# A two-layer hybrid network on one Trainium2 core: the causal attention's preparation in one stage by token tiles, and its probability transposes one step later

## What was changed

Two things are edited. The seven stages ahead of the causal attention become one stage, `rope_front`: all its loads are issued at its start, and each of 16 token tiles is projected, multiplied by the cosine and the sine straight out of PSUM, combined, transposed two tiles later and copied to its place; V and the band are copied by ACT, the band two blocks at a time with tiles 8 to 15 through one PSUM bank. In `attend`, used by both attentions, transposes, copies and products with V of pair p-1 stand where those of pair p stood, the probabilities have three buffers for two, ACT puts its copy between the two exponentials of a pair, and the steps that close a unit come one pair later.

```diff
+class Norm:
+    def __init__(self, nc, s, X, XN, XT, C, banks):
+        self.nc, self.X, self.XN, self.XT, self.C, self.banks = nc, X, XN, XT, C, banks
+        self.st, self.mv = s.sb("ln_stats", [P, NT, 6]), s.sb("ln_meanvar", [P, NT, 2])
+        self.var, self.rstd, self.mhalf = (s.sb(f"ln_{n}", [P, NT]) for n in ("var", "rstd", "mhalf"))
+        self.stats, self.mvs, self.vare, self.rst, self.xn, self.half, self.turned, self.copied = (
+            s.sem(f"ln_{n}") for n in ("stats", "mv", "vareps", "rstd", "xn", "half", "turned", "copied"))
+    def statistics(self, dve, b):
+        nc = self.nc
+        for t in range(b * TB, (b + 1) * TB):
+            nc.vector.bn_stats(self.st[:, t, :], self.X[:, t, :]).then_inc(self.stats, 1)
+        for t in range(b * TB, (b + 1) * TB):
+            dve.wait_ge(self.stats, t + 1)
+            nc.vector.bn_aggr(self.mv[:, t, :], self.st[:, t, :]).then_inc(self.mvs, 1)
+        own = slice(b * TB, (b + 1) * TB)
+        dve.wait_ge(self.mvs, (b + 1) * TB)
+        nc.vector.tensor_scalar_add(self.var[:, own], self.mv[:, own, 1], 1e-5).then_inc(self.vare, 1)
+    def scale(self, dve, b):
+        dve.wait_ge(self.rst, b + 1)
+        for t in range(b * TB, (b + 1) * TB):
+            self.nc.vector.tensor_scalar(self.XN[:, t, :], self.X[:, t, :], self.mv[:, t, 0:1], self.rstd[:, t:t + 1],
+                                         ALU.subtract, ALU.mult).then_inc(self.xn, 1)
+    def roots(self, pool):
+        self.nc.gpsimd.memset(self.mhalf[:, :], -0.5).then_inc(self.half, 1)
+        pool.wait_ge(self.half, 1)
+        for b in range(BATCH):
+            own = slice(b * TB, (b + 1) * TB)
+            pool.wait_ge(self.vare, b + 1)
+            self.nc.gpsimd.tensor_tensor(self.rstd[:, own], self.var[:, own], self.mhalf[:, own], ALU.pow).then_inc(self.rst, 1)
+    def turn(self, pe, b):
+        pe.wait_ge(self.xn, TB * (b + 1))
+        for k in range(KT):
+            if b > 0:
+                pe.wait_ge(self.copied, 2 * (b - 1) + k + 1)
+            for t in range(TB):
+                mm = self.nc.tensor.transpose(self.banks[k][:, t * P:(t + 1) * P],
+                                              self.XN[:, TB * b + t, k * P:(k + 1) * P], self.C.ident[:, :])
+            mm.then_inc(self.turned, 1)
+    def copy(self, act, b):
+        for k in range(KT):
+            act.wait_ge(self.turned, 2 * b + k + 1)
+            self.nc.scalar.copy(self.XT[:, k, b * SEQ:(b + 1) * SEQ], self.banks[k][:, :]).then_inc(self.copied, 1)
...
-def rotate(nc, name, QK, QR, cos_sin):
...
         return (place(p)[2] + 1) * P if causal else SEQ
     with Stage(nc, name) as s:
-        PR = [[s.sb(f"PR{i}{j}", [P, SEQ]) for j in range(2)] for i in range(2)]
+        PR = [[s.sb(f"PR{i}{j}", [P, SEQ]) for j in range(2)] for i in range(3)]
         PT = [[s.sb(f"PT{i}{j}", [P, SEQ]) for j in range(2)] for i in range(4)]
         NM, SUM = s.sb("NM", [P, 2, TB, SLOTS]), s.sb("SUM", [P, 2, TB, SLOTS])
         REC = s.sb("REC", [P, TB, SLOTS, DH])
...
                     if p >= 1:
                         pe.wait_ge(copied[j], p)
                     for k in range(width(p) // P):
-                        mm = nc.tensor.transpose(TP[j][:, k * P:(k + 1) * P], PR[p % 2][j][:, k * P:(k + 1) * P],
+                        mm = nc.tensor.transpose(TP[j][:, k * P:(k + 1) * P], PR[p % 3][j][:, k * P:(k + 1) * P],
                                                  C.ident[:, :])
                     mm.then_inc(turned[j], 1)
...
                                              C.ident[:, :])
                 mm.then_inc(rturned, 1)
             scores(0)
-            for p in range(PAIRS + 4):
+            for p in range(PAIRS + 5):
                 if p + 1 < PAIRS:
                     scores(p + 1)
-                if p >= UP and p % UP == 3:
+                if p >= UP and p % UP == 4:
                     turn_sums(p // UP - 1)
-                if p < PAIRS:
-                    if p >= UP and p % UP == 3:
-                        pe.wait_ge(shares, p // UP)
-                    transposes(p)
-                if p % 2 == 0 and 2 <= p <= PAIRS:
-                    values(p // 2 - 1)
+                    pe.wait_ge(shares, p // UP)
+                if 1 <= p <= PAIRS:
+                    transposes(p - 1)
+                if p % 2 == 1 and 3 <= p <= PAIRS + 1:
+                    values((p - 3) // 2)
         @blk.scalar
         def _(act):
-            def exp(p):
-                u, g, t, q0 = place(p)
-                for j in range(2):
+            def exp(p, j):
+                    u, g, t, q0 = place(p)
                     slot = (q0 + j) * NG + g
                     act.wait_ge(maxed, 2 * p + j + 1)
-                    if p >= 2:
-                        act.wait_ge(turned[j], p - 1)
-                    nc.scalar.activation(PR[p % 2][j][:, 0:width(p)], SC[p % 2][j][:, 0:width(p)], ACT.Exp,
+                    if p >= 3:
+                        act.wait_ge(turned[j], p - 2)
+                    nc.scalar.activation(PR[p % 3][j][:, 0:width(p)], SC[p % 2][j][:, 0:width(p)], ACT.Exp,
                                          bias=NM[:, u % 2, t, slot:slot + 1], scale=-1.0 if causal else 1.0,
                                          accum_out=SUM[:, u % 2, t, slot:slot + 1]).then_inc(exped, 1)
...
                 b, side = divmod(u, 2)
                 act.wait_ge(rturned, u + 1)
                 nc.scalar.copy(XT[:, side, b * SEQ:(b + 1) * SEQ], TP[0][:, :]).then_inc(shares, 1)
-            exp(0)
-            for p in range(PAIRS + 4):
+            exp(0, 0)
+            exp(0, 1)
+            for p in range(PAIRS + 5):
                 if p + 1 < PAIRS:
-                    exp(p + 1)
-                if p >= UP and p % UP == 3:
+                    exp(p + 1, 0)
+                if p >= UP and p % UP == 4:
                     share(p // UP - 1)
-                if p < PAIRS:
-                    copy(p)
-                if causal and p >= UP and p % UP == 1:
+                if 1 <= p <= PAIRS:
+                    copy(p - 1)
+                if p + 1 < PAIRS:
+                    exp(p + 1, 1)
+                if causal and p >= UP and p % UP == 2:
                     act.wait_ge(argd, p // UP)
                     nc.scalar.activation(EO[:, :, :], ARG[:, :, :], ACT.Exp).then_inc(offset, 1)
...
                 dve.wait_ge(ld, 16)
                 mask(0)
             maximum(0)
-            for p in range(PAIRS + 4):
+            for p in range(PAIRS + 5):
                 if causal and p % (2 * TB) == 2 and p // (2 * TB) + 1 < UNITS * NG:
                     mask(p // (2 * TB) + 1)
                 if p + 1 < PAIRS:
                     maximum(p + 1)
+                if p >= UP and p % UP == 4:
+                    divide(p // UP - 1)
+                if 1 <= p <= PAIRS:
+                    copy(p - 1)
+                if p >= UP and p % UP == 2 and causal:
+                    offset_argument(p // UP - 1)
                 if p >= UP and p % UP == 3:
-                    divide(p // UP - 1)
-                if p < PAIRS:
-                    copy(p)
-                if p >= UP and p % UP == 1 and causal:
-                    offset_argument(p // UP - 1)
-                if p >= UP and p % UP == 2:
                     invert(p // UP - 1)
-def negated_row(nc, name, row, dst):
...
                                  start=True, stop=True).then_inc(made, 1)
-def bias_band(nc, name, bias_rev, flip, row, band, heads):
...
+def rope_front(nc, name, X, XN, XT, QKT, band, noff, row, W, C):
+    heads = 32
     with Stage(nc, name) as s:
+        wqk, wv = s.sb("w_qk", [P, KT, 2 * DM]), s.sb("w_v", [P, KT, DM])
+        cs = s.sb("cos_sin", [P, TB, 2, 4])
+        PC, PS, Y = ([s.sb(f"{n}{i}", [P, 2 * DM]) for i in range(2)] for n in ("by_cos", "by_sin", "rotated"))
         r = s.sb("row", [heads, 3 * P])
-        rising = s.sb("rising", [P, heads, 2 * P])
-        fl = s.sb("flip", [P, P])
-        bank = [s.ps(f"bank{i}") for i in range(8)]
-        filled, ld, st, sk, made, copied = (s.sem(n) for n in (
-            "filled", "loaded", "stored", "rising_loaded", "made", "copied"))
+        rising, fl = s.sb("rising", [P, heads, 2 * P]), s.sb("flip", [P, P])
+        xp = [s.ps(f"xp{i}") for i in range(2)]
+        qkb, tb = [s.ps(f"qk_bank{i}") for i in range(2)], [s.ps(f"turn_bank{i}") for i in range(2)]
+        vb, bb = s.ps("v_bank"), s.ps("band_bank")
+        N = Norm(nc, s, X, XN, XT, C, xp)
+        (wl, csl, nl, rl, filled, st, sk, negated, qkm, vm, vc, mul, rot, turned, qkc, made, bc) = (s.sem(n) for n in (
+            "weights_loaded", "cos_loaded", "offset_loaded", "row_loaded", "filled", "row_stored", "rising_loaded", "negated",
+            "qk_made", "v_made", "v_copied", "products", "rotated", "turned", "qk_copied", "band_made", "band_copied"))
         blk = s.block()
-        @blk.vector
-        def _(dve):
```

(165 more changed lines are left out.)

## The computation

```python
x = x + _L0_attn_a_ref(_layernorm(x), ...)     # 8 heads, softmax without mask
x = x + _L0_ffn_ref(_layernorm(x), ...)
x = x + _L0_attn_b_ref(_layernorm(x), ...)     # 32 heads, causal
...

def _L0_attn_b_ref(hidden_states, Wq, Wk, Wv, Wo, learnable_bias, softmax_offset):
    H, D = 32, 8
    q, k, v = ((hidden_states @ W.T).reshape(B, S, H, D) for W in (Wq, Wk, Wv))
    q, k = _apply_rope(q, cos, sin), _apply_rope(k, cos, sin)   # x1*c - x2*s, x1*s + x2*c on halves of 4
    scores = einsum('bhid,bhjd->bhij', q, k) * D ** -0.5
    diag = i - j
    scores += where(0 <= diag < 128, learnable_bias[:, diag], 0)
    scores = where(diag >= 0, scores, -inf)
    m = maximum(max(scores, -1), softmax_offset)
    p = exp(scores - m)
    out = (p @ v) / (sum(p, -1) + exp(softmax_offset - m))
    return out.reshape(B, S, 256) @ Wo.T
```

## Where the time went without the edit

| | |
|---|---|
| time, median of 3 | 4826.66 us (4815.23 to 4828.56) |
| profiled execution | 4818.34 us, span 4816.6 us |
| busy share of the span | PE 86%, DVE 56%, ACT 47%, POOL 13% |
| granted TensorE clock, mean | 0.916 of full |

### Profiler output for the unedited kernel

How to read it: one execution, slowest core, us unless ns; L and a number is a source line. 1 busy time by engine, 2 the same in 40 slices (tenths; PEclk the granted TensorE clock), 3 DMA queues, 4 the chain that set the end, 5 groups by cost and what they waited for, 6 DMA issues and landing times. The chain is left out here.

```text
span 4816.6 us, 79776 instructions
## 1 busy us (share of the span) xinstructions
PE 4127.5 (86%) x27938; PEld 2744.5 (57%) x27938; DVE 2708.7 (56%) x7137; ACT 2249.6 (47%) x6159; POOL 631.5 (13%) x555
## 2 busy tenths in 40 slices
PE   5888848888879599986999999999999999977667
PEld 3555524444445366664666666666666666744344
DVE  3653346767652488875666655666566666432342
ACT  1541105656531266653655656555565555622111
POOL 0000000000000144441111111111111111111011
PEclk8878978989889699997999999999999999979879
DMA  2000010000000256654333223333223322221002
GB/s 69 1 1 24 9 41 1 2 2 2 2 16 13 76 200 212 212 190 88 82 82 82 77 72 81 82 82 74 70 80 82 79 72 75 51 85 60 11 31 77
DMA packets 402162, 318.92 MB, mean 66 GB/s; under 512 B 289200, under 2 KB 339056, under 8 KB 399728
## 3 DMA queue, kind: packets, MB, share of 16 engines
q1 hardware_dynamic: 398704, 305.53, 22.1%
q0 software_dynamic: 3072, 8.39, 0.5%
HBM read 195.94 MB, written 117.88 MB: 65 GB/s over the span
## 5 line engine op out<-in xcount | busy, mean ns | idle before, releaser
L2071 ACT ACTIVATE d_heads_VP<-d_heads_chain,d_GALL 128x128 f32<-128x128 f32 x512 | 187.8, 367 | 662.9 <-PE d_heads_chain L1973 661.3
L2217 DVE SCALAR_TENSOR_TENSOR d_heads_S<-d_heads_S,d_GALL,d_heads_chain 128x128 f32<-128x128 f32 x768 | 232.4, 344 | 436.6 <-PE d_heads_chain L1978 436.6
L582 ACT ACTIVATE b_heads_PR<-b_heads_sc,b_heads_NM 128x384 f32<-128x384 f32 (+3 forms) x512 | 265.6, 523 | 249.9 <-DVE b_heads_NM L647 249.6
L1681 DVE SCALAR_TENSOR_TENSOR d_front_CY<-d_front_proj,d_CW,d_front_CY 128x511 f32<-128x511 f32 (+2 forms) x384 | 274.0, 745 | 69.2 <-ACT d_front_CY L1599 64.7
L528 PE MATMUL b_heads_tp<-all_ident,b_heads_PR 128*128 128x128 f32 x1280 | 233.1, 303 | 80.2 <-ACT b_heads_PT L590 29.0
L1887 PE MATMUL d_heads_value<-all_XT,d_heads_WVZ 128*128 128x512 f32 x512 | 271.1, 612 | 29.4 <-DMA d_heads_WVZ<-w_d_qkvz 29.4
L2150 POOL TENSOR_TENSOR d_heads_RM<-d_heads_MS,d_heads_mhalf 128x4 f32<-128x4 f32 x128 | 130.4, 1019 | 1205.4 <-DVE d_heads_MS L2230 1205.4
L2195 DVE SCALAR_TENSOR_TENSOR d_heads_CY<-d_heads_value,d_CW,d_heads_CY 128x511 f32<-128x511 f32 (+2 forms) x384 | 284.4, 741 | 1.8
L1908 PE MATMUL d_heads_value<-d_heads_WVZ,all_XT 128*128 128x256 f32 x1024 | 273.3, 390 | 13.3 <-DVE d_heads_CY L2195 13.3
L528 PEld LDWEIGHTS b_heads_tp<-all_ident,b_heads_PR 128*128 128x128 f32 x1280 | 150.0, 151 | 232.1 <-ACT b_heads_PR L582 173.2
L2005 PE MATMUL d_heads_projected<-d_heads_WO,d_heads_OT 128*128 128x256 f32 x1024 | 274.6, 391 | 0.7 <-ACT d_heads_OT L2090 0.7
(11 more groups left out here) (316 smaller groups left out, 8935.2 us busy)
## 6 DMA issues: line engine op xcount, KB each, us to landing
d_kq<-d_front_KQ SPq DMA_DIRECT2D x64, 768.0 KB, 4.5
d_heads_KQ<-d_kq SPq DMA_DIRECT2D x64, 768.0 KB, 5.0
d_heads_GE<-d_gerows SPq DMA_DIRECT2D x128, 256.0 KB, 5.3
d_front_GR<-d_grows SPq DMA_DIRECT2D x32, 512.0 KB, 6.6
d_it<-d_front_LI SPq DMA_DIRECT2D x64, 256.0 KB, 2.1
d_l<-d_front_LI SPq DMA_DIRECT2D x64, 256.0 KB, 4.1
d_heads_ITB<-d_it SPq DMA_DIRECT2D x128, 128.0 KB, 2.7
d_heads_INV<-d_l SPq DMA_DIRECT2D x256, 32.0 KB
```

The lines of the kernel that those rows point to most:

```text
L582: nc.scalar.activation(PR[p % 2][j][:, 0:width(p)], SC[p % 2][j][:, 0:width(p)], ACT.Exp, bias=NM[:, u % 2, t, slot:slot + 1], scale=-1.0 ...
L1681: stt(y, FB[2 * (i % 2) + c][:, 0:SEQ - j], CW[:, n, 3 - j:4 - j], y, ALU.mult, ALU.add).then_inc(convstep if j < 3 else convs, 1)
L2217: stt(S[:, h, :], S[:, h, :], gate(i, GEL0 + h, c), R[h][:, HD:2 * HD], ALU.mult, ALU.add).then_inc(su, 1)
```

## On the chip

The kernel now needs 2.4% less time.

The changed kernel takes 4705.75 us (median of 4, 4702.51 to 4706.76) against 4821.14 us before: ratio 0.9762, 95% interval [0.9747, 0.9777], 115 us less. Its profiled execution took 4706.56 us with a span of 4704.8 us, 111.8 us shorter than the span before.

A forecast was written before the change was run, and what follows sets the result against it. No engine bounds the seven stages, only order; in causal attention DVE's 437 us are the floor, PE's 525 close behind. Gains 70 + 100 + 40 = 210 give about 4615 us, with new waits 4630; 8 in 10 between 4560 and 4720.

The forecast's parts named there:

- The forecast put 70 us on it: Seven stages ahead of the causal attention: overlapped in one stage, they go from 164 to 95 us, about 70 gained.
- The forecast wait of PE for ACT between two band blocks: New front: a tile's two band blocks share one bank, so PE waits for ACT's copy between them; no separate size.
- the terms of 100 and 40 us: Gains forecast from the new attention order: about 100 us in the causal attention, about 40 in the first attention.
- PE's 525 us of busy time, with DVE's 437 as the floor behind it: Causal attention, 624 us: DVE's 437 busy us are the floor, PE's 525 come close behind; 525 taken as its new time.
- the forecast of 195 us: First attention, 234 us with PE busy 205 at clock 0.80: PE nearer its limit, so 195 us, about 40 gained.
- the inversion still stops DVE and PE: End of each attention unit: the inversion was said to go on stopping DVE and PE; no size given.
- The mechanism of the order: Causal attention: transposes a pair later no longer hold PE until the newest exponential is done, so scores reach DVE earlier; 100 us.
- the named danger: Attention pairs: ACT's copy between exponentials waits for transposes, delaying the second; 0.5 us for 320 pairs, 160 lost, 4917 us; slower 0.04.

## Looking back

### Why the prediction was right about the front and too high for the attention

**Main cause.** The kernel became 115 us faster (ratio 0.9762 [0.9747, 0.9777]) mainly because the work ahead of the causal attention no longer runs as seven stages one after the other: with the one-stage front alone and the old attention, the kernel took 4742 us, ratio 0.9863 [0.9838, 0.9888], which is 66 us, and in the trace that stretch went from 163 to 91 us. The new attention order alone gave 4782 us, ratio 0.9937 [0.9916, 0.9958], which is 30 us. The forecast was 4630 us, 4560 to 4720; measured were 4706, near the slow end.

**The front: right in mechanism, and in size partly by luck.** The forecast put 70 us on it, from 164 to 95 us, since no engine was busy more than 82 us there and the rest was order and waiting for loads. It came to 91 us, 72 gained: PE's standstills of 37 us through the rotation, of 24 us for the band's rows and of 4 to 5 us for each weight are gone. The forecast wait of PE for ACT between two band blocks that share a bank exists and costs 6.1 us in all. Two terms missed and nearly cancel. PE's work, taken at 82 us, lasted 70, as the granted clock was 0.94 instead of 0.71; PE's standing still, for which the forecast left 13 us, came to 21, of which 8.9 us lie at the end, ahead of the first causal scores.

**The attention: the terms of 100 and 40 us were mis-sized; they measured 32 and 7.** The failed step is that PE's 525 us of busy time, with DVE's 437 as the floor behind it, were taken as the time to be reached, as if the order could remove every standstill of PE. In the steady pairs, at full clock, PE was busy 15.16 of 17.62 us for eight causal pairs. That left 2.5 us, 79 us over the 32 such groups, and the order took 1.64 of them (to 15.98 us), which is 52 us and not 100; in the changed kernel PE still waits 0.9 us a group for DVE's copy. For the first attention the forecast of 195 us lay below PE's own 205 busy us and gave no reason why these should shrink: the clock stayed at 0.80 and PE was busy 208 us. At full clock a pair of steps of 5.6 us became 5.2 us (2.8 to 2.6 us a pair), 13 us over 64 pairs and not 40.

**What the steady pairs gained was partly lost at the units' ends.** The forecast named them ("the inversion still stops DVE and PE") and set no price. At each of the 16 ends a reciprocal of 512 elements per partition holds DVE for 3.35 us, PE stands still for 3.5 and 1.1 us in the causal units, and the granted clock falls to half (1.2 GHz), in the changed kernel for 7 to 17 us, while PE is the engine that limits. In sum the first attention ran 92 us at half clock in both kernels, and the causal one 124 before and 145 after. What a us at half clock costs is shown by units of the same instructions in one run, that of the changed kernel with a shorter inversion: 0.46 us in the first attention (26.04 against 22.90 us, with 6.8 us at half clock and none) and 0.38 in the causal one (73.69 against 68.50, with 17.1 us and 3.4). By these, an estimate, the changed kernel lost some 42 and 55 us to the low clock. The causal term can so be followed from 52 to 32 us. Units with the same 17 us at half clock took 80.19 us before and 75.09 after, 5.1 us less each and 41 over eight; the other 11 of the 52 are missing around the ends, for a reason that stays open. The 21 us more at half clock cost about 8, which leaves 33. The Trainium skill's page "TensorE: Matmul & The Clock Gate", section Terms, puts the penalty of throttled time at that time multiplied by one minus the granted share, here one half. The first attention comes near it with 0.46, the causal one is lower with 0.38.

That the stop and what follows it is costly was shown by making it short: inverting the 16 or 64 sums and copying them out to 512 took the changed kernel from ratio 0.9762 to 0.9638, 60 us, of which the stop, shorter by 2.4 to 2.7 us, explains at most about 40 over 16 units. The kernel before gained 39 us by the same edit (24 to 54), which the stop alone can explain. In the first attention the time at half clock fell from 92 to 34 us and the stretch from 235 to 197. In the causal attention it hardly fell (145 to 139 us), so there the low clock is not tied to the inversion's length alone: PE still stood still for 1.2 and 1.6 us at an end, and 26 of the 145 us lie at the stage's start. Which pauses bring the clock down there is open.

**The mechanism of the order was half right, and the named danger pointed the wrong way.** The forecast had it that a transpose placed a pair later no longer holds PE until the newest exponential is done, and that the danger was ACT's copy between the two exponentials. Before, PE waited in eight causal pairs 1.0 us for ACT's copy, which frees the one transpose bank of the second head, and 0.8 us for the newest exponential. With the new front and the transposes later, but the copy behind both exponentials, eight causal pairs took 17.64 us, as before, and the kernel 4766 us, slower than the new front with the old order (ratio 0.9918 against 0.9863), and PE still waited 1.0 us for the copy. With the new front, the old order and only the copy moved between the exponentials the kernel took 4746 us, no better than without (0.9859 against 0.9863), and PE waited 1.9 us for the exponential. Each half removes one wait of PE and leaves the other; in the causal attention the 1.64 us come only with both. In the first attention the copy alone gained, 228 us instead of 242.

### What to carry to other kernels

Do not take an engine's whole idle time as what a new order will give. Look at one period of the steady state at full clock, engine by engine, and ask which wait each part of the change removes; here the steady period left 2.5 of 17.6 us, 79 us over the stretch, and the order took two thirds of it. When a chain passes through a single bank, as in the causal attention here, moving the work that fills the bank later may help only if the copy that frees it is moved ahead as well. And price each recurring stop at the stop plus what the clock costs afterwards, for which two units of the same instructions at different granted clocks give the figure.

### What the runs showed of the hardware that was not expected

A reciprocal on DVE costs by its elements: 128x512 took 3.35 us, 128x64 0.55 and 128x16 0.25, where a copy of 128x512 took 0.43.

The first masked queries of the causal attention, a `tensor_scalar` of 128x512 on DVE that takes 0.48 us in mid-stage, took 5.63 us at the stage's start, while POOL cleared a buffer:

```profile
651.03 6.96 POOL L512 MEMSET b_heads_VZ<- 128x4096 f32 x2 [45.49 <-POOLq L40]
...
652.64 5.63 DVE L635 TENSOR_SCALAR b_heads_QM<-b_QKT,b_heads_quarter 128x512 f32<-128x512 f32 x1 [5.81 <-DMA b_heads_quarter<-c_quarter]
...
658.33 0.81 PE L538 MATMUL b_heads_sc<-b_QKT,b_heads_QM 32*128 32x128 f32 x8 [8.86 <-DVE b_heads_QM L635]
```

DVE ended 0.3 us after the second of the two clears, and PE stood still for 8.86 us until then. In the kernel before, DVE began 1.8 us into the clears instead of 1.6 and took 1.97 us, and PE stood still for 5.29 us. The Trainium skill's page "SBUF — State Buffer", section "Who interferes with whom", says that DVE in a two-port mode, which `tensor_scalar` can enter, and GpSimd exclude each other for a whole instruction on a shared port pair. The rows of POOL and DVE agree with that, but no run here moved the clearing away.
